# Message layers of a graph network: transposed one-hots compared instead of transposed on TensorE, windows copied by ScalarE, and one gather in 64 replaced by 128 row transfers from SyncE

### What does this kernel compute?

```python
def _L1_gnn_ref(x, edge_index, edge_attr, msg_w, msg_b, upd_w, upd_b):
    src, dst = edge_index[0], edge_index[1]
    for l in range(3):
        x_i = x[dst]
        x_j = x[src]
        m_in = jnp.concatenate([x_i, x_j, edge_attr], axis=1)
        m = jax.nn.relu(m_in @ msg_w[l] + msg_b[l])
        agg = jax.ops.segment_sum(m, dst, num_segments=n)
        u_in = jnp.concatenate([x, agg], axis=1)
        x = jax.nn.relu(u_in @ upd_w[l] + upd_b[l])
    return x

x = _layernorm(x + attention(x, src, dst))
x = _layernorm(x + _L1_gnn_ref(x, edge_index, edge_attr, ...))
```

### What was edited?

In the message layers alone:

- TensorE no longer transposes the one-hots, and ScalarE no longer copies them out of PSUM. Instead VectorE makes the transposed one-hots itself: SyncE loads the destinations of a half (relative to each tile's first block, as bf16) from a new DRAM array `rel_rows` into all 128 partitions, and VectorE compares them with the partition's number and that number plus 128, four instructions of 512 columns for each half. `rel_rows` is made once, in the prologue, by VectorE and SyncE.
- ScalarE, no longer VectorE, copies the windows of P, eight of 384 columns for each half, at places it loads into its own registers.
- Iterations go in pairs. The last of the 64 tiles of a pair is not fetched by GpSimd: SyncE loads 128 indices in groups of 16 into registers and issues one transfer for each row of `q_table`, spread in groups over the pair between its other loads. VectorE adds that tile's rows with an instruction of its own.

```diff
+RG = 16
+ROW_GROUPS = ((32, 16), (32, 16), (32, 0), (0, 0))
+PAIRS = ITERS // 2
+ROWS_2 = 16 * (2 * H - 1)
+HALVES = 4 * ITERS + 1
...
+        rel_rows = nc.dram_tensor("rel_rows", (1, (TILES + H) * PART), BF16).ap()
...
+        row_idx = sb("row_idx", [1, PART], I32)
+        rows_x = sb("rows_x", [PART, D])
...
+        rel_bc = sb("rel_bc", [PART, 2, H * PART], BF16)
...
+        hot_q = [hot_t[:, :, :, :].rearrange("p a b n -> p (a b n)")] + [
+            x_t_raw[:, k * 512:(k + 1) * 512].bitcast(BF16) for k in range(3)]
+        hot_q = [a.rearrange("p (j t e) -> p j t e", j=2, t=H // 2) for a in hot_q]
...
+            sp.wait_ge(s_relp, 2)
+            sp.dma_start(rel_rows[:, 0:TILES * PART].rearrange("o (p e) -> (o p) e", p=PART), rel_p
+                         ).then_inc(s_relrow, 16)
+            sp.dma_start(rel_rows[:, TILES * PART:(TILES + H) * PART], rel_p[0:1, 0:H * PART]).then_inc(s_relrow, 16)
             iterations(sp, ITERS, load0)
...
+                def rel_load(i, k, first):
+                    if not (first and k < 2):
+                        sp.wait_ge(s_hott, held(sp, layer * (2 * HALVES) + (i * 8 + 2 * k - 2)))
+                        hold_waits(sp, s_past[4])
+                    at = held(sp, i * 4 + k)
+                    sp.dma_start(rel_bc[:, k % 2, :], rel_rows[:, ds(at * (H * PART), H * PART)]
+                                 .partition_broadcast(PART)).then_inc(s_relb[k % 2], 16)
...
+                def some_rows(k0, n):
+                    for k in range(k0, k0 + n, RG):
+                        at = load_rows(sp, row_regs, row_idx, k)
+                        for j in range(RG):
+                            sp.dma_start(rows_x[k + j:k + j + 1, :], q_table[ds(at[j], 1), :]).then_inc(s_rowx, 16)
+
+                def body(j, first, last):
+                    gp = held(sp, layer * PAIRS + j)
+                    i, g = held(sp, j * 2), held(sp, gp * 2)
+                    load(i, g, gp, False, first, 1)
+                    sp.dma_start(row_idx[:, :], src_rows[:, ds(j * PART, PART)]).then_inc(s_rowi, 16)
+                    if not first:
+                        sp.wait_ge(s_add, g * 4)
+                        hold_waits(sp, s_past[4])
+                    sp.wait_ge(s_rowi, gp * 16 + 16)
+                    hold_waits(sp, s_past[4])
+                    i1, g1 = held(sp, i + 1), held(sp, g + 1)
+                    nxt = ((i, g, False, 1), (i1, g1, True, 0), (i1, g1, True, 1),
+                           (held(sp, i + 2), held(sp, g + 2), False, 0))
+                    k = 0
+                    for (n1, n2), (i_, g_, odd, b) in zip(ROW_GROUPS, nxt):
+                        if last and i_ is nxt[3][0]:
+                            break
+                        if k:
+                            load(i_, g_, gp, odd, False, b)
+                        rel_load(i_, 2 * b, first and k == 0)
+                        some_rows(k, n1)
+                        rel_load(i_, 2 * b + 1, first and k == 0)
+                        some_rows(k + n1, n2)
+                        k += n1 + n2
+
+                load(0, held(sp, layer * ITERS), None, False, True, 0)
+                rel_load(0, 0, True)
+                rel_load(0, 1, True)
+                body(0, True, False)
+                with sp.Fori(1, PAIRS - 1) as j:
+                    body(j, False, False)
+                body(PAIRS - 1, False, True)
+                rel_load(ITERS - 1, 4, False)
...
-                            gather(rows, q_table, b, h * H, h * H + H, s_rows[b][h])
-                iterations(pool, ITERS, gathers)
+                            gather(rows, q_table, b, h * H, h * H + H - odd * b * h, s_rows[b][h])
...
+                def some_windows(q, at, lo):
+                    for t in range(lo, lo + H // 2):
+                        last = nc.scalar.copy(win[:, H * (q % 2) + t, :], p3[:, ds(at[t] * PW, 2 * PW)])
+                    last.then_inc(s_winm, 1)
...
-                            p = 4 * q + k
-                            act.wait_ge(s_t, g16 + (p + 1))
-                            if not first or p >= 2:
-                                act.wait_ge(s_pre, g16 + (p - 1))
-                            nc.scalar.copy(hot_t[:, p % 2, :, :].rearrange("p a b -> p (a b)"), t_bank(p)
-                                           ).then_inc(s_tc, 1)
+                        at = load_blocks(act, regs[:H], block_row, (i * 4 + q + 1) * H, H)
+                        if not (first and q == 0):
+                            part_hi(g4, q - 1)
+                            act.wait_ge(s_pre, g16 + 4 * q)
+                            hold_waits(act, s_past[3])
+                        some_windows(q + 1, at, 0)
+                        if not (first and q == 0):
+                            part_mid(g4, q - 1)
+                        some_windows(q + 1, at, H // 2)
...
-                        def turn(p):
-                            pe.wait_ge(s_hot, hb + (2 * p + 2))
-                            for tt in range(2):
-                                for j in range(2):
-                                    last = nc.tensor.transpose(
-                                        t_bank(p)[:, tt * 256 + j * PART:tt * 256 + (j + 1) * PART],
-                                        hot[:, 2 * p + tt, j * PART:(j + 1) * PART], ident_b[:, :])
-                            last.then_inc(s_t, 1)
-
-                        turn(4 * q)
...
-                            pe.wait_ge(s_tc, g16 + (p + 1))
+                            if k % 2 == 0:
+                                pe.wait_ge(s_hott, hb + (2 * q + k // 2 + 1))
+                                pe.wait_ge(s_winm, hb + (2 * q + k // 2 + 1))
...
-                                            o, hot_t[:, p % 2, tt, j * PART:(j + 1) * PART],
+                                            o, hot_q[q % 2 * 2 + k // 2][:, j, t % 4, :],
...
+            pro.link(v.tensor_scalar(first_b[:, :], dst_p[:, :, 0], 7, 7, ALU.arith_shift_right, ALU.logical_shift_left))
+            v.tensor_tensor(rel_p.rearrange("p (t e) -> p t e", e=PART), dst_p,
+                            first_b[:, :].unsqueeze(2).to_broadcast([PART, TILES // PART, PART]), ALU.subtract
+                            ).then_inc(s_relp, 2)
...
+                def turned_hot(q, i, u):
+                    if u == 0:
+                        n = (ITERS * 2 + 1, ITERS * 2)[q % 2]
+                        dve.wait_ge(s_relb[q % 2], held(dve, layer * (16 * n) + (i * 32 + q // 2 * 16 + 16)))
+                    o, rel_e = hot_q[q % 2 * 2 + u], rel_bc[:, q % 2, u * 512:(u + 1) * 512]
+                    for j, p in enumerate((pidx, pidx_hi)):
+                        last = v.tensor_scalar(o[:, j, :, :].rearrange("p t e -> p (t e)"), rel_e, p[:, :], None,
+                                               ALU.is_equal)
+                    last.then_inc(s_hott, 1)
+
+                def prepare(q, lo, hi):
 
                     b, h = q // 2 % 2, q % 2
                     for t in range(lo, hi):
                         c = h * H + t
-                        v.tensor_copy(win[:, H * h + t, :], p3[:, ds(at[t] * PW, 2 * PW)])
                         v.tensor_scalar(hot[:, K * b + c, :], iota[:, :], relc[:, b, c:c + 1], None,
                                         ALU.is_equal).then_inc(s_hot, 1)
...
+                            prepare(q + 1, t, t + 1)
+                            if t in (2, 6):
+                                turned_hot(q + 1, i, t // 4)
...
+                        if q < 3:
+                            dve.wait_ge(s_rows[b][h], g * 128 + 128)
+                        else:
+                            dve.wait_ge(s_rows[b][h], gp * ROWS_2 + (ROWS_2 if odd else 16 * H))
+                        n = H - 1 if q == 3 and odd else H
+                        add = v.tensor_tensor(pre_bank(q)[:, 0:n, :], rows[:, b, h * H:h * H + n, :],
+                                              pre_bank(q)[:, 0:n, :], ALU.add)
+                        if n < H:
+                            dve.wait_ge(s_rowx, gp * (16 * PART) + 16 * PART)
+                            add = v.tensor_tensor(pre_bank(q)[:, n, :], rows_x[:, :], pre_bank(q)[:, n, :], ALU.add)
+                        add.then_inc(s_add, 1)
...
+def load_rows(engine, regs, row_idx, at):
+
+    engine.load(regs, row_idx[0:1, at:at + RG])
+    return [engine.snap(r, min_val=0, max_val=N - 1) for r in regs]
...
+        "src_rows": src_p.reshape(TILES, PART)[4 * K - 1::4 * K].reshape(1, -1),
```

More of the change, by code:

```diff
@@ L81, in held, with build @@
     return value if isinstance(value, int) else engine.snap(value)
-def build(nc, x, src_cols, dst_cols, dst_flat, dst_first, dst_last, edge_t, attn_l, attn_r,
+def build(nc, x, src_cols, src_rows, dst_cols, dst_flat, dst_first, dst_last, edge_t, attn_l, attn_r,
           w_ij, w_e, w_u, b_u, masks, out):
@@ L123, in build @@
         pidx = sb("pidx", [PART, 1])
+        pidx_hi = sb("pidx_hi", [PART, 1])
```

(115 more changed lines are left out.)

1 line of the change is left out of this document (removed).

### What did one profiled run look like?

The page is one execution under the profiler, slowest core; times in us unless marked ns, Lnnn a source line. Parts: engine busy times, 40 slices in busy tenths (PEclk is TensorE's granted clock), DMA queues, the critical chain, the costliest instruction groups (busy, mean ns, idle before and its releaser), DMA issues.

```text
span 8947.6 us, 305648 instructions
## 1 busy us (share of the span) xinstructions
PE 6879.1 (77%) x103650; PEld 5759.0 (64%) x103650; DVE 6392.2 (71%) x24634; ACT 3132.1 (35%) x7461; POOL 6426.9 (72%) x6813
## 2 busy tenths in 40 slices
PE   3555555554688888888888888888888988888887
PEld 2444444443577777777767777777766777777775
DVE  7777787777766676667666666666666666666776
ACT  3444444444233333333343333333333333333333
POOL 5777777775477777777667777777756777777773
PEclk8666666666676666666676666666676566666676
DMA  4222222221111111111111111111111111111111
GB/s 70 44 42 44 43 44 43 43 44 34 49 36 36 36 36 36 36 36 36 31 42 36 36 36 36 36 36 36 36 32 40 36 36 36 36 36 36 36 37 45
DMA packets 423383, 349.00 MB, mean 39 GB/s; under 512 B 243053, under 2 KB 301325, under 8 KB 423055
## 3 DMA queue, kind: packets, MB, share of 16 engines
q0 software_dynamic: 212992, 220.23, 12.5%
q1 hardware_dynamic: 210319, 127.86, 5.6%
HBM read 307.59 MB, written 40.00 MB: 39 GB/s over the span
## 4 chain that ended last, share of the span: by engine, by line
PE 37%; POOL 24%; issue 16%; DVE 13%; ACT 3%; DMA 3%; DVEq 3%; ACTq 1%; POOLq 0%; SPq 0%
POOL rows_raw L455 24%; PE ps L916 13%; PE ps L875 9%; PE ps L912 8%; PE ps L891 5%; ACT hot_t L677 3%; DVE ps L1318 2%; DMA rows_raw<-x_ext,idx 2%; DVE shared L1271 2%; DVE agg_raw L1282 2%; DVE shared L1270 2%; DVEq L1356 1%; PE ps L827 1%; DVE shared L1018 1%; PE ps L813 1%
## 5 line engine op out<-in xcount | busy, mean ns | idle before, releaser
L455 POOL DMA_INDIRECT rows_raw<-q_table,idx x4992 | 4746.7, 951 | 1550.1 <-issue 1503.9
L1282 DVE TENSOR_TENSOR agg_raw<-agg_raw,ps 128x128 f32 x4992 | 1403.5, 281 | 1506.9 <-PE ps L875 967.3
L916 PE MATMUL ps<-shared,hot_t 128*128 128x64 bf16 x29952 | 2300.8, 228 | 0.0
L912 PE MATMUL ps<-w_e,edge_f 51*128 51x64 bf16 x14976 | 1570.0, 223 | 809.5 <-ACT hot_t L677 802.2
L455 POOL DMA_INDIRECT rows_raw<-x_ext,idx x1664 | 1592.2, 957 | 585.0 <-issue 580.5
L875 PE MATMUL ps<-shared 128*128 128x64 bf16 x29952 | 1887.8, 230 | 15.2 <-DVE agg_raw L1282 14.1
L916 PEld LDWEIGHTS ps<-shared,hot_t 128*128 128x128 bf16 x29952 | 1567.9, 118 | 388.1
L875 PEld LDWEIGHTS ps<-shared 128*128 128x128 bf16 x29952 | 1709.9, 125 | 18.0 <-DVE agg_raw L1282 17.6
L677 ACT COPY hot_t<-ps 128x512 bf16<-128x512 bf16 x2496 | 1398.2, 590 | 870.3 <-PE ps L891 867.7
L912 PEld LDWEIGHTS ps<-w_e,edge_f 51*128 51x128 bf16 x14976 | 846.1, 108 | 1247.7 <-ACT hot_t L677 884.3
L1271 DVE TENSOR_SCALAR shared<-iota,relc 128x256 bf16<-128x256 bf16 x5016 | 1475.1, 294 | 0.0
(11 more groups left out here) (167 smaller groups left out, 4957.9 us busy)
## 6 DMA issues: line engine op xcount, KB each, us to landing
rows_raw<-q_table,idx POOLq DMA_INDIRECT x4992
edge_f<-e_parts SPq DMA_DIRECT2D x312, 192.0 KB
rows_raw<-x_ext,idx POOLq DMA_INDIRECT x1664
e_parts<-x_t_raw SPq DMA_DIRECT2D x104, 192.0 KB, 2.1
x_t_raw<-in_edge_t SPq DMA_DIRECT2D x104, 128.0 KB
q_table<-shared SPq DMA_DIRECT2D x75, 128.0 KB, 2.0
idx<-in_src_cols SPq DMA_DIRECT2D x416, 8.0 KB
x_ext<-xs_t SPq DMA_DIRECT2D x2, 1617.0 KB, 20.6
```

Of the source, the lines that this page charges most:

```text
L455: nc.gpsimd.indirect_dma_start(dest[:, b, t, :], None, table, IndirectOffsetOnAxis(ap=idx[:, b, t:t + 1], axis=0)).then_inc(s, 16)
L912: nc.tensor.matmul(o, edge_f[0:KE, b, h * H + t, :], w_e3[0:KE, s, :], start=(s == 0), stop=False)
L916: last = nc.tensor.matmul(o, hot_t[:, p % 2, tt, j * PART:(j + 1) * PART], win[:, H * (q % 2) + t, j * PW + s * D:j * PW + (s + 1) * D], s ...
L1282: v.tensor_tensor(a, a, agg_slot(tau)[:, :, 0:D], ALU.add).then_inc(s_acc, 1)
```

### How fast was the old version?

| | |
|---|---|
| time, median of 3 runs | 8942.25 us (8930.66 to 8953.43) |
| time of the profiled execution | 8949.43 us, span 8947.6 us |
| TensorE matmul / weight load | 6879.1 us (77%) / 5759.0 us (64%), x103650 each |
| VectorE | 6392.2 us (71%), x24634 |
| ScalarE | 3132.1 us (35%), x7461 |
| GpSimd | 6426.9 us (72%), x6813 |
| granted TensorE clock, mean | 0.655 of full speed |
| DMA | 349.00 MB, 39 GB/s |

### What did the forecast say?

GpSimd's gathers were taken to pace the message layers: 8942 us, less 98 for 78 fewer gathers, plus 6 for a later start, gives 8850 us, with 8 chances in 10 for 8825 to 8960 us.

### What happened to the run time?

Slower: a run takes 10.0% more time than it did.

The changed kernel took 9835.03 us (median of 4 runs, 9827.01 to 9837.86) against 8947.84 us of the kernel before beside it: 1.0996 times as long, with a 95% interval of 1.0979 to 1.1012. That is 887 us slower. The profiled execution spans 9836.1 us.

A forecast was written before the change was run, and what follows sets the result against it.

The forecast's parts named there:

- what one gather in 64 is worth: Message layers: GpSimd loses 26 gathers in each layer, 78 in all, at 1.254 us each, 98 us saved.
- the other engines have room: Message layers: TensorE should keep up with a half of 9.9 us, VectorE drops 2.2 us and gains 1.8, ScalarE fits the windows.
- The comparison of 512 columns: VectorE's four new comparisons in each half: 0.45 us estimated from 295 ns for 256 columns, 1.8 us together.
- the start: Before GpSimd's first gather at 56.09 us: SyncE also stores rel_rows and a further 0.85 MB comes in, some 6 us lost.
- the sum of SyncE's round: SyncE's 128 row transfers in a pair of iterations: 0.4 to 0.45 us each, about 55 us of the pair's 79 us.
- the strongest way to the other side: SyncE's rows at 0.6 us each: about 90 us a pair with other loads, about 9700 us in all; slower had chance 0.18.
- the threshold: SyncE's row transfers: at 0.53 us a row the kernel's time would be near the old one.

### Why was the prediction wrong?

The prediction was 8850 us, faster; the changed kernel took 9835.03 us, 1.0996 times the kernel before (1.0979 to 1.1012).

**The main cause.** SyncE's program became a loop of 92.2 us for each pair of iterations, against the 79 us that GpSimd needs for 63 gathers: 73 us of issuing, with the pair's last broadcast load of destinations behind all 128 rows, and then 19 us in which the next rows wait for the half that needs that load. Each of the 75 full rounds is 12 us longer than the old 80.2 us, which makes 900 us where 887 were measured. With SyncE's row transfers taken out, all gathers back on GpSimd and everything else of the change kept, the kernel took 8942.6 us, so the new one-hots and the windows are no part of the loss. With the row transfers put on the kernel before, without any broadcast loads, it took 8967.63 us, so the rows alone are not the loss either: it is the two in one program. With the pair's last broadcast load moved ahead of the last 16 rows, and nothing else changed, it took 9371.99 us, so 463 of the 887 us hang on the place of one transfer.

**Right: what one gather in 64 is worth once the one-hots are compared.** The prediction held that GpSimd's gathers, 1.254 us each, pace the message layers, and that 78 fewer are worth 98 us. With compared one-hots, without the last tile of every 64 and without any transfers in its place, the kernel took 8843.5 us, 99 us less than with all gathers. That GpSimd alone paced the kernel before is less sure. It hardly waited there, but VectorE hardly waited for its rows either; this is VectorE's wait from 2400 to 4400 us:

```profile
DVE ps L1318 <- DMA rows_raw<-q_table,idx: 17.0, 18, 1.3
```

With compared one-hots and all gathers it waited 202.5 us in 1000. So the other engines seem to have had little room behind GpSimd in the kernel before, and to have got it from the new one-hots; whether 98 us could be had without them was not tried.

**Right: the other engines have room.** Compared one-hots and ScalarE's windows with all gathers on GpSimd gave 0.999 times the time before (0.9974 to 1.0007). The comparison of 512 columns took 0.365 us where 0.45 was estimated. What TensorE and VectorE save is not seen, because they then wait for GpSimd.

**Not shown: the start.** The first gather came at 60.03 us, not 56.09, so 4 us later where 6 were put down for the store of the destinations and their load. But with the row transfers on the kernel before, which makes no such store, it came at 59.83 us, and in the other runs with the store at 62.88 us and later. So the size is near, and what made it is open; it is small beside 887 us.

**Wrong: the sum of SyncE's round.** The prediction put 55 us on the 128 rows of a pair, from 0.4 to 0.45 us for a row, and named SyncE as the strongest way to the other side, but only through a slower row, at 0.6 us. The row itself was estimated well: SyncE issues one each 0.41 us. Two terms stood at nothing in the sum.

- *The registers.* For every 16 rows SyncE loads 16 indices from SBUF. The load takes 1.15 to 1.42 us, and from the last row ahead of it to the next row 2.03 us pass instead of 0.41, so 1.62 us are added eight times, 13 us a pair:

```profile
4588.20 0.23 SPq L481
4588.47 1.23 SPq L1472
4589.73 0.19 SPq L1473
...
4589.96 0.17 SPq L1473
...
4590.23 0.27 SPq L481
```

These are steps of the chain of work that ended last in the changed kernel; L481 is a row transfer, L1472 the register load, L1473 the arithmetic on the loaded values. With the other loads, SyncE issues for 73.4 us. When the registers were loaded once a pair, which also took the address arithmetic out of most rows (0.32 us each), this stretch was 51.5 us and the kernel took 8859.1 us, near the forecast time. The price could have been read in the trace of the kernel before, where ScalarE loads 16 registers at a time (count, then min/median/max in ns):

```profile
L1356 ACTq TENSOR_LOAD <-block_row x105: 1008/1021/1222, 60.5 to 2187.8; - x105
```

The Trainium skill, DMA: Bandwidth & Descriptors, in the section Latency and other measured facts, puts a floor of about 600 ns under a `tensor_load`. The loads of 16 registers lie above it, at 1.01 us and more, but the figure is no floor here: in the same trace VectorE's shortest load, of one register, took 0.31 us, and its loads of eight took about 0.60 us. The time goes with the number of registers.

- *The wait at the end of the round.* The prediction said that the rows can start only after the last addition of the pair before, but it put no time on this and compared issue time alone with the pair's 79 us, as if SyncE could start again at once. It also did not ask what stands behind the rows: the last broadcast load of the pair does, and the eighth half of the pair cannot be worked without it. The next rows, in turn, must wait until VectorE has added the 64th tile, because they go to the same buffer, and until new indices have landed. Over 75 rounds this is 19.0 us in the mean: 3.9 us for the broadcast to land, 12.3 us for the rest of one half and the whole next one, and 2.8 us for the next indices and the steps between. With 73.2 us of issuing that is the round of 92.2 us. By this sum, a round without the register loads (79 us) or without the wait (73 us) would have stayed near or below GpSimd's 79 us; no run took out either alone.

**Wrong: the threshold.** The prediction said that 0.53 us a row would bring the time near the old one. With the register loads spread over the rows, a row costs 0.41 + 1.62 / 16, about 0.51 us, and the kernel is 887 us slower, because the 19 us of waiting come on top.

The Trainium skill says in DMA: Bandwidth & Descriptors, Anatomy of one DMA, that a semaphore wait happens on the issuing sequencer before dispatch. The trace agrees. These are the waits of SyncE's sequencer in the changed kernel from 2354 to 4420 us, 22 rounds of one layer:

```profile
SPq L1467 <- DVE x_t_raw L1361: 110.8, 22, 6.3
SPq L1467 <- PE ps L1001: 65.8, 22, 6.2
SPq L1467 <- DMA row_idx<-in_src_rows: 39.4, 21, 3.9
```

The second is the edge-feature load's wait for TensorE, 3.0 us a round, and the load of the next indices, which needed nothing of TensorE, stood behind it. In the same way VectorE stood 11.44 us for a broadcast of destinations for which nothing but its place behind the rows was missing. The same page of the Trainium skill, in Issuing engines are not separate DMA queues, calls the sequencer time that it takes to initiate a DMA usually small beside the DMA itself; for transfers of one row of 256 bytes it was the largest entry in this kernel's chain, 30% of it.

### What carries over to other kernels?

Before work is moved to an engine that only issues transfers, write its program down as a loop: add up everything it issues, the register loads and the address arithmetic too, and then the wait from its last issue to the first one of the next round. A load that others wait for goes ahead of bulk issue work and not behind it, and the load after it too: when one broadcast load was moved ahead of 16 rows, the next one became late in its place. A load that waits for nothing should not stand behind one that waits. A second copy of the buffer that the small transfers fill, and a second one for their indices, would take the consumer's latency out of the round; neither was tried here.

### What did the runs show of the hardware?

A transfer of one row with its address in a register costs SyncE 0.41 us of its sequencer, and 0.32 us where the address arithmetic has been done; 16 registers loaded from SBUF cost 1.62 us between two transfers. So 128 rows take SyncE about 66 us, where one indirect gather of 128 rows takes GpSimd 1.254 us.

A load of registers from SBUF took 0.31 us for one, about 0.60 us for eight and 1.10 to 1.12 us for 16 on VectorE, 1.01 to 1.22 us for 16 on ScalarE, and 1.15 to 1.42 us for 16 on SyncE.

The granted clock fell though the time did not change. These are the busy times of the engines from 3000 to 4800 us, with the granted clock after them, for the kernel before and for the one with compared one-hots and all gathers on GpSimd:

```profile
3000.00:4800.00 1800.00, 1562.38 (x23407) 1307.65 (x23404) 1241.41 (x4812) 591.34 (x1090) 1314.67 (x1405) 0.66 0.16 36
```

```profile
3000.00:4800.00 1800.00, 1487.02 (x20669) 1191.05 (x20668) 1183.19 (x4120) 793.13 (x1776) 1318.81 (x1406) 0.52 0.27 62
```

TensorE did without the transposes, 20669 matmuls instead of 23407, and was granted 0.52 of full speed on average, near the lower level of 1.2 GHz, instead of 0.66; the mean matmul of the sums took 242 instead of 230 ns. Both kernels took the same time. What made the clock fall was not tried.
